# Skip term of a Mamba-2 stage moved from VectorE into a diagonal matmul on TensorE, with normalisation, B/C silu and the matmul order rearranged

**Profiler page.** How to read it: one execution, slowest core, us unless ns; L and a number is a source line. 1 busy time by engine, 2 the same in 40 slices (tenths; PEclk the granted TensorE clock), 3 DMA queues, 4 the chain that set the end, 5 groups by cost and what they waited for, 6 DMA issues and landing times. The chain is left out here.

```text
span 1250.6 us, 22581 instructions
## 1 busy us (share of the span) xinstructions
PE 1117.0 (89%) x7986; PEld 931.1 (74%) x7986; DVE 770.3 (62%) x2353; ACT 650.1 (52%) x1287; POOL 429.0 (34%) x475
## 2 busy tenths in 40 slices
PE   4899999996799999992999999999998369999996
PEld 3667777774699999991777777777776249999996
DVE  3577777773265646433578778778776436566534
ACT  2577777772243434431757657657664024454542
POOL 1355555553241411105354454454332235111101
PEclk9799999999699999995999999999999569999998
DMA  3200000001210000001000000000000111000000
GB/s 82 66 1 0 0 0 0 0 1 34 60 43 1 1 2 1 1 1 42 9 2 26 1 1 26 1 2 1 1 2 1 35 42 60 1 10 1 10 1 18
DMA packets 23626, 18.36 MB, mean 15 GB/s; under 512 B 3400, under 2 KB 22384, under 8 KB 23536
## 3 DMA queue, kind: packets, MB, share of 16 engines
q1 hardware_dynamic: 23536, 17.19, 4.6%
HBM read 16.13 MB, written 1.05 MB: 14 GB/s over the span
## 5 line engine op out<-in xcount | busy, mean ns | idle before, releaser
L625 DVE SCALAR_TENSOR_TENSOR tokens_a<-ps,gates,tokens_a 128x128 f32<-128x128 f32 x512 | 144.1, 344 | 213.6 <-PE ps L521 210.9
L313 POOL TENSOR_TENSOR probs<-probs,rden 128x1024 f32<-128x1024 f32 x64 | 121.3, 1895 | 145.1 <-DVE rden L291 145.1
L418 POOL TENSOR_TENSOR norm<-norm,neg_half 128x4 f32<-128x4 f32 x36 | 36.6, 1018 | 360.0 <-DVE norm L414 360.0
L551 ACT ACTIVATE tokens_b<-ps,cols 128x512 f32<-128x512 f32 x128 | 81.1, 684 | 124.9 <-PE ps L513 124.9
L551 ACT ACTIVATE f_hidden<-ps,cols 128x512 f32<-128x512 f32 x128 | 81.1, 684 | 100.3 <-PE ps L513 100.3
L521 PEld LDWEIGHTS ps<-f_W,f_hidden 128*128 128x128 f32 x1024 | 123.9, 191 | 5.4 <-ACT f_hidden L551 0.4
L521 PEld LDWEIGHTS ps<-e_W,tokens_b 128*128 128x128 f32 x1024 | 124.0, 192 | 5.0
L242 ACT ACTIVATE probs<-ps,nm 128x256 f32<-128x256 f32 x256 | 118.3, 481 | 13.3 <-DVE nm L285 13.3
L521 PE MATMUL ps<-f_W,f_hidden 128*128 128x128 f32 x1024 | 124.5, 275 | 0.0
L521 PE MATMUL ps<-e_W,tokens_b 128*128 128x128 f32 x1024 | 124.4, 275 | 0.0
L235 ACT COPY probsT<-ps 128x1024 f32<-128x1024 f32 x64 | 64.8, 1013 | 70.2 <-PE ps L207 70.1
(11 more groups left out here) (229 smaller groups left out, 2665.8 us busy)
## 6 DMA issues: line engine op xcount, KB each, us to landing
e_W<-in_L_ffn_w_dram SPq DMA_DIRECT2D x32, 128.0 KB, 2.3
f_W<-in_L_ffn_w_dram SPq DMA_DIRECT2D x32, 128.0 KB, 2.4
m_cw<-in_L_attn_conv_w_dram SPq DMA_DIRECT2D x4, 768.0 KB, 4.1
in_all<-in_L_attn_in_w_dram SPq DMA_DIRECT2D x1, 1288.0 KB, 7.2
x_all<-in_L_attn_X_dram SPq DMA_DIRECT2D x4, 256.0 KB, 3.6
out_dram<-x_all SPq DMA_DIRECT2D x4, 256.0 KB, 2.3
Wq<-in_L_attn_Wq_dram SPq DMA_DIRECT2D x1, 512.0 KB, 5.1
Wpost<-in_L_attn_Wpost_dram SPq DMA_DIRECT2D x4, 128.0 KB, 5.2
```

The source lines that it names most:

```text
L313: g.tensor_tensor(slot, slot, rden[:, j1 % 4, :].rearrange("p (w o) -> p w o", o=1).broadcast_to([P, W, 256]), ALU.mult).then_inc(s["n_rea ...
L551: last = a.activation(self.mem.hidden[:, k % 2, h, :], self.H[:, k % 2, h, :], self.func, bias=self.bias_of(n, h))
L625: last = v.scalar_tensor_tensor(out=acc[:, t, :], in0=self.Y[:, j % 2, t * P:(t + 1) * P], scalar=self.gates(of)[:, t, gate:gate + 1], in1 ...
```

**Old kernel.**

| what | value |
|---|---|
| time, median of 3 runs (lowest to highest) | 1254.6 us (1252.33 to 1255.31) |
| the profiled execution: time, span in the profile | 1252.33 us, 1250.6 us |
| busy over the span: TensorE matmul, VectorE, ScalarE, GpSimd | 89%, 62%, 52%, 34% |
| busy in 760 to 800 us, inside the Mamba stage: the same engines | 38.77, 32.25, 25.07, 16.08 us of 40 |

**Computes.**

```python
def _mamba2(x, ...):                     # x is the layernorm of the residual, times ln_w, plus ln_b
    zxbcdt = einsum('bld,de->ble', x, in_w)
...
    xBC = silu(conv)                     # causal convolution over 4 tokens, with bias
    xs = xBC[..., :D_INNER].reshape(Bb, L, NHEADS, HEADDIM)      # 4 heads of 64
    Bm = xBC[..., D_INNER:D_INNER + D_STATE]                     # 64 wide
    Cm = xBC[..., D_INNER + D_STATE:]                            # 64 wide
...
    def step(h, t_in):
        h = h * dA_t[:, :, None, None] + dBx_t[..., None] * B_t[:, None, None, :]
        y = einsum('bhpn,bn->bhp', h, C_t)
...
    y = y + Dp[None, None, :, None] * xs                         # the skip term
    y = y.reshape(Bb, L, D_INNER)
    y = y * silu(z)
    y = y * rsqrt(mean(y * y, axis=-1) + EPS) * norm_w
    return einsum('ble,ed->bld', y, out_w)
for i in range(4):
    x = x + _mamba2(_layernorm(x, ln_w[i], ln_b[i]), ...)
```

**Modification.** Four things are changed, all in the Mamba stage.

- The skip term is no longer added by VectorE. Eight diagonal 128 x 128 matrices (`diagD`, one per layer and half of the channels) are made once ahead of the stage, and `product` begins with two fp32 matmuls of 256 columns that put `diagD` times `xs` into the same PSUM bank in which the rest is accumulated. `gated` becomes one multiplication of that bank by the gate, and the bank is free for the next pair when `y2_ready` comes.
- Normalisation moves from four ScalarE instructions (and one small VectorE instruction for their bias) to four VectorE `tensor_scalar` instructions, behind `weights`.
- The silus of B and C become one over 128 partitions; VectorE then copies C down to partitions 0 to 63, and the matmul of `begin` waits for that copy.
- TensorE's order changes: `output` comes before `carried`, and in the second pair X1's convolution comes behind `carried` instead of ahead of it.

```diff
--- before.py
+++ after.py
@@ -1011,6 +1011,9 @@
         for hh in range(2):
             rows = slice(64 * hh, 64 * hh + 64)
             link(v.tensor_copy(mem.Dcol[rows, :, c], raw[rows, 2, :, 2 * c + hh]))
+    for l in range(L):
+        for c in range(2):
+            link(v.tensor_scalar(mem.diagD[:, l, c, :], mem.ident[:], mem.Dcol[:, l, c:c + 1], None, ALU.mult))


 RESET, NO_LIMIT = -30000.0, -1e30
@@ -1091,8 +1094,8 @@
     s = {n: mem.sem("m_" + n) for n in (
         "cw_in prep_step wx_ready bn merged var_ready rstd_ready xn_ready xT_mm xnT_sb xh_sb xl_sb conv_mm silu_sb dt_mm "
         "x4_ready ax_ready u_ready a_ready cu_mm cu_sb aT_mm high_sb low_sb blk_ready blkU_ready ab_mm scan_ready carry_mm g_mm "
-        "g21_sb e_ready xs_mm dtx_ready dtxw_ready M_ready M21_ready y_mm skip_ready y2_ready sq_ready sum_ready so_mm ms_ready rs_ready "
-        "x_done shift_ready dt_step pads").split()}
+        "g21_sb e_ready xs_mm dtx_ready dtxw_ready M_ready M21_ready y_mm y2_ready sq_ready sum_ready so_mm ms_ready rs_ready "
+        "x_done ct_ready dt_step pads").split()}

     def unit_tiles(M):
         return 4 * (M % 4)
@@ -1143,8 +1146,8 @@
                                      m.blkA[:, half * 512:half * 512 + 512], start=True, stop=True)
                 last.then_inc(s["ab_mm"], 1)
                 wait(pe, s["M_ready"], g)
-                B, C = m.B[:, M % 2, :], m.C[:, M % 2, :]
-                pe.wait_ge(s["silu_sb"], 5 * M + BC + 1)
+                B, C = m.BC[0:64, M % 2, :], m.CT[:, M % 2, :]
+                pe.wait_ge(s["ct_ready"], M + 1)
                 t0, t1 = slice(p * 256, p * 256 + P), slice(p * 256 + P, p * 256 + 256)
                 for i, (rows, cols) in enumerate(((t0, t1), (t0, t0), (t1, t1))):
                     at_ = (256, 0, P)[i]
@@ -1232,15 +1235,18 @@
                 par, l = g % 2, M // 4
                 pe.wait_ge(s["M21_ready"], g + 1)
                 pe.wait_ge(s["dtxw_ready"], g + 1)
-                wait(pe, s["skip_ready"], 2 * g)
+                wait(pe, s["y2_ready"], g)
                 dtx, dtxw, Mx, M21 = m.dtx[:, par, :], m.dtxw[:, par, :], m.M[:, par, :], m.M21[:, par, :]
+                for c in range(2):
+                    pe.matmul(Yp[:, c * 256:c * 256 + 256], mem.diagD[:, l, c, :], m.xs[:, M % 2, c, p * 256:p * 256 + 256],
+                              start=(c == 0), stop=False)
                 for c in range(2):
                     for i in range(2):
                         for hh in range(2):
                             h = 2 * c + hh
                             pe.matmul(Yp[64 * hh:64 * hh + 64, c * 256 + i * P:c * 256 + i * P + P],
                                       dtx[:, i * 256 + h * 64:i * 256 + h * 64 + 64],
-                                      Mx[:, h * 256 + i * P:h * 256 + i * P + P], start=(c == 0 and i == 0), stop=False)
+                                      Mx[:, h * 256 + i * P:h * 256 + i * P + P], start=False, stop=False)
                     for hh in range(2):
                         h = 2 * c + hh
                         last = pe.matmul(Yp[64 * hh:64 * hh + 64, c * 256 + P:c * 256 + 256], dtxw[:, h * 64:h * 64 + 64],
@@ -1258,18 +1264,19 @@
                         conv(U, BC)
                     if p == 1 and exists(U):
                         conv(U, Z0)
-                        conv(U, X1)
-                        pe.wait_ge(s["low_sb"], U + 1)
+                    if g >= 1:
+                        if p == 1 and exists(U):
+                            pe.wait_ge(s["low_sb"], U + 1)
+                        output(g - 1)
                     if M >= 0:
                         carried(g, p)
-                    if g >= 1:
-                        output(g - 1)
                     if p == 0 and exists(U):
                         conv(U, X0)
                         decay_ends(U, g)
                     if p == 0 and exists(U + 1):
                         tokens_across(U + 1)
                     if p == 1 and exists(U):
+                        conv(U, X1)
                         conv(U, Z1)
                     if p == 1 and exists(U + 1):
                         steps_of(U + 1, g)
@@ -1294,20 +1301,8 @@
                     a.activation(m.gT[:, par, int(part == Z1), :], shared(part, U), ACT.Silu).then_inc(s["silu_sb"], 1)
                 else:
                     bias = at["conv_b"][:, (U // 4) * 3 + chunk(part):(U // 4) * 3 + chunk(part) + 1]
-                    src = shared(part, U)
-                    if part == BC:
-                        a.activation(m.B[:, par, :], src[0:64, :], ACT.Silu, bias=bias[0:64, :])
-                        a.activation(m.C[:, par, :], src[64:P, :], ACT.Silu, bias=bias[64:P, :]).then_inc(s["silu_sb"], 1)
-                    else:
-                        a.activation(m.xs[:, par, chunk(part), :], src, ACT.Silu, bias=bias).then_inc(s["silu_sb"], 1)
-
-            def normalise(U):
-                base = unit_tiles(U)
-                a.wait_ge(s["shift_ready"], U + 1)
-                wait(a, s["xT_mm"], U)
-                for q in range(4):
-                    a.activation(m.xn[:, q, :], xm[:, base + q, :], ACT.Identity, bias=m.shift[:, q:q + 1],
-                                 scale=m.rstd[:, q:q + 1]).then_inc(s["xn_ready"], 1)
+                    out = m.BC[:, par, :] if part == BC else m.xs[:, par, chunk(part), :]
+                    a.activation(out, shared(part, U), ACT.Silu, bias=bias).then_inc(s["silu_sb"], 1)

             def tokens_out(U):
                 src, lnw, lnb = shared(XT, U), at["ln_w"][:, U // 4:U // 4 + 1], at["ln_b"][:, U // 4:U // 4 + 1]
@@ -1326,8 +1321,6 @@
                         a.activation(m.eu[:], m.ax[:], ACT.Exp, scale=-1.0).then_inc(s["u_ready"], 1)
                     if M >= 0:
                         exponentials(g)
-                    if p == 0 and exists(U + 1):
-                        normalise(U + 1)
                     if p == 0 and exists(U):
                         silu(U, BC)
                         silu(U, X0)
@@ -1436,19 +1429,16 @@
                 v.wait_ge(s["y_mm"], g + 1)
                 v.wait_ge(s["silu_sb"], 5 * M + 5)
                 wait(v, s["so_mm"], g - 1)
-                for c in range(2):
-                    v.scalar_tensor_tensor(out=m.yD[:, c, :], in0=m.xs[:, M % 2, c, p * 256:p * 256 + 256],
-                                           scalar=mem.Dcol[:, M // 4, c:c + 1], in1=Yp[:, c * 256:c * 256 + 256],
-                                           op0=ALU.mult, op1=ALU.add).then_inc(s["skip_ready"], 1)
-                v.wait_ge(s["skip_ready"], 2 * g + 2)
-                v.tensor_tensor(blocks(m.y2[:, par, :], 2), m.yD[:], m.gT[:, M % 2, :, p * 256:p * 256 + 256],
+                v.tensor_tensor(blocks(m.y2[:, par, :], 2), blocks(Yp, 2), m.gT[:, M % 2, :, p * 256:p * 256 + 256],
                                 ALU.mult).then_inc(s["y2_ready"], 1)

-            def shift(U):
+            def normalise(U):
+                base = unit_tiles(U)
                 v.wait_ge(s["rstd_ready"], U + 1)
-                wait(v, s["xn_ready"], 4 * U)
-                v.scalar_tensor_tensor(out=m.shift[:], in0=m.mv[:, :, 0], scalar=-1.0, in1=m.rstd[:], op0=ALU.mult,
-                                       op1=ALU.mult).then_inc(s["shift_ready"], 1)
+                wait(v, s["xT_mm"], U)
+                for q in range(4):
+                    v.tensor_scalar(m.xn[:, q, :], xm[:, base + q, :], m.mv[:, q, 0:1], m.rstd[:, q:q + 1],
+                                    ALU.subtract, ALU.mult).then_inc(s["xn_ready"], 1)

             for x in (m.xh, m.xl):
                 for n in range(2):
@@ -1461,14 +1451,14 @@
                         decays_split(U)
                     if M >= 0:
                         begin(g, M, p)
-                    if p == 0 and exists(U + 1):
-                        shift(U + 1)
                     if p == 0 and exists(U):
                         softplus(U)
                     if g >= 1:
                         mean_square(g - 1)
                     if M >= 0:
                         weights(g)
+                    if p == 0 and exists(U + 1):
+                        normalise(U + 1)
                     if g >= 1:
                         residual(g - 1)
                     if p == 1 and exists(U + 2):
@@ -1476,6 +1466,9 @@
                     if p == 1 and exists(U + 1):
                         steps_in(U + 1)
                         tokens_low(U + 1)
+                    if p == 1 and exists(U):
+                        v.wait_ge(s["silu_sb"], 5 * U + 1)
+                        v.tensor_copy(m.CT[:, U % 2, :], m.BC[64:P, U % 2, :]).then_inc(s["ct_ready"], 1)
                     if M >= 0:
                         gated(g, M, p)
             mean_square(PAIRS - 1)
@@ -1593,7 +1586,7 @@
         mem.upto, mem.after = mem.sb("upto", [P, P]), mem.sb("after", [P, P])
         mem.limit = mem.sb("limit", [P, 8, P])
```

(6 more changed lines are left out.)

**Estimate beforehand.** The prediction took TensorE to bound the Mamba stage: 1254.6 us plus 29 for the added matmuls less 18 of returned waits gives nearly 1266 us. It forecast 1265 us, range 1248 to 1280.

**Outcome.** Slower: a run takes 0.56% more time than it did.

The changed kernel takes 1261.7 us (median of 7 runs, 1257.09 to 1262.55) against 1254.6 us (7 runs, 1252.33 to 1256.31): 1.0056 times the time before, 95% interval 1.0045 to 1.0067. It is slower by 7.1 us. The forecast was 1265 us.

A forecast was written before the change was run, and what follows sets the result against it.

The forecast's parts named there:

- TensorE bounds the stage: Mamba stage: TensorE's matmuls busy 38.77 of 40 us at full clock, so added work lengthens it unless TensorE's waits go.
- The matmuls add 0.9 us per pair, 29 us: TensorE, Mamba stage: two new fp32 matmuls of 256 columns cost 0.9 us per pair, 29 us for 32 pairs.
- Two thirds of 27 us of waits come back, 18 us: TensorE's waits for scan, silu's bank, decay exponentials and Z1's bank total 27 us; about two thirds, 18 us, should return.
- TensorE's waits for the scan and for Z1's bank: Mamba stage: the new order should end TensorE's waits of 7.8 us for the scan and 6.9 us for Z1's bank.
- those for the silu of B and C (6.5 us) and for the decay exponentials (5.9 us): TensorE's waits of 6.5 us for the silu's bank and 5.9 us for exponentials; the lighter ScalarE should end most.
- way to end faster: All 27 us of waits go; shorter gate and earlier output end short semaphore waits, 13 us more: nearly 1244 us.
- Neither engine sets the pace: VectorE and ScalarE, Mamba stage: their changed work counts only through TensorE waits it ends; VectorE's additions about equal its removals.
- come late, just when TensorE asks for them: Mamba stage: normalised tiles now come late from VectorE when TensorE needs them; no separate time given.

**Why the prediction was right, and in which steps it was not.**

The prediction said 1265 us, range 1248 to 1280, most likely slower. It was 1261.7 us. The direction and most of the size were right; how the returned time was accounted for was not.

The main cause: the change puts two fp32 matmuls of 256 columns per pair on TensorE, which paces the stage. The changed kernel with only these two matmuls left out took 1233.0 us, 28.7 us less than with them. The new order of TensorE's tasks returns the larger part of the rest: made alone, on the kernel before, it gave 1237.7 us, 16.8 us less. With the order and the skip term's move together and nothing else changed the kernel took 1254.9 us, the time before. The last 6.8 us, nearly the whole measured loss of 7.1 us, come with the rest: the normalisation moved from ScalarE to VectorE, the single silu of B and C, and the copy of C. That the kernel is slower at all is thus due to both: the matmuls use up what the order returned, and the other moves add the loss. Those moves with the new order, but without the matmuls, would not have helped either: with the skip term kept on VectorE the kernel took 1265.1 us.

- **TensorE bounds the stage: right.** With the order and the matmuls alone the matmul rows are busy for 40.00 of 40 us at full clock in 760 to 800 us. The Trainium skill (Perfetto Trace Analysis, Identifying the Most-Contended Engine) holds matmul busy time no good measure of how near TensorE is to its limit, and asks for its share of peak arithmetic and the busy share of the weight loads. The trace agrees that the two differ: the changed kernel's weight loads are busy for 33.35 of 40 us in this stretch, where they were for 31.18.
- **The matmuls add 0.9 us per pair, 29 us: right.** The size was taken from four fp32 matmuls of 128 columns, whose weight loads take 0.97 us; measured were 28.7 us, or 0.90 us per pair, with VectorE's work kept the same.
- **Two thirds of 27 us of waits come back, 18 us: near in size, wrong in its account.** With the two matmuls left out, the rest of the change had returned 1254.6 - 1233.0 = 21.6 us. The prediction expected the new order to end TensorE's waits for the scan and for Z1's bank (14.7 us together), and the lighter ScalarE to end most of those for the silu of B and C (6.5 us) and for the decay exponentials (5.9 us). The order alone ended the first two, but for 1.3 us, and the one for the silu too, with ScalarE's work unchanged. That it returned 16.8 us, near the 14.7, is partly luck: the output projection of the pair before (`output`), now asked for earlier, waited for 16.6 us where it had waited for 3.6. The wait for the exponentials hardly moved: 5.4 us with the order alone, 4.3 with order and matmuls and ScalarE unchanged, 4.4 in the changed kernel. So no return of the lighter ScalarE is seen. What came back beyond the order is seen at VectorE's shorter gate, which the prediction counted only in its way to end faster: the new waits in front of `output` fell from 16.6 us to 4.0 in the kernel without skip term and matmuls, and to 3.4 in the one with order and matmuls alone, while they were still 9.4 us with the skip term on VectorE and all else changed. This goes most of the way to say why, on top of the order, moving the skip term cost 17.2 us and not 28.7.
- **"Neither engine sets the pace": the step that failed.** The prediction treated what goes onto VectorE and what leaves it as an even trade that counts only through the waits that it ends. It also opens waits, since VectorE makes its results in one fixed order. With the skip term put back on VectorE and the rest of the change kept, the kernel took 1265.1 us, 32.1 us more than with no skip term at all, and TensorE waited for normalised tiles in 14 of the 16 units. VectorE's busy share does not tell the two apart: in 760 to 800 us it was 34.33 us in this kernel and 34.72 us in the one without skip term. The normalisation, the single silu and the copy of C cost 27.4 us with the skip term on VectorE (1265.1 against 1237.7 us) and 6.8 us with it on TensorE (1261.7 against 1254.9 us).
- **Normalised tiles "come late, just when TensorE asks for them": named, but given no time.** Of the moves' 6.8 us the profiled executions show two parts. At the first pair TensorE stood idle for 2.24 us for these tiles; the granted clock was then 0.56 from 620 to 625 us and 0.76 in the next 5 us, where it had been 1.00 in the kernel before, and the first gate came 5.2 us later, counted from the stage's start. With these first tiles made one turn earlier the clock stayed at 1.00 and the first gate started at 622.2 instead of 626.9 us, but the median fell by only 1.9 us, to 1259.8. Later, TensorE waited for 0.73 or 0.74 us in each of five units, 3.7 us together. In each of the five a normalising instruction took about 1.16 us instead of 0.34, beside a GpSimd subtraction, and the other units of the loop had no such wait. How the 6.8 us of the medians divide between the two parts stays open, since no run removed the second.

In steps that were each measured: the order alone, -16.8 us; from there to no skip term at all, with the other moves made, 1233.0 - 1237.7 = -4.7 us, which is the shorter gate's return less the cost of the moves; the two matmuls, +28.7 us. That is 7.2 us against 7.1 measured. The two things that the sum of the forecast left out, the return of the shorter gate and the cost of the late tiles, go opposite ways, so that it came within 4 us is in part luck. It is an account of single steps taken in one order; in another order the shares differ, as the skip term's move alone shows, which cost 14.1 us.

The Trainium skill (Perfetto Trace Analysis, Optimizing Scalar/DVE Operations) says that of operations either engine can do VectorE is the faster where it has a performance mode for them, but that with VectorE saturated moving some to ScalarE may pay. No row tells the mode. By the median a normalising instruction took 341 ns on VectorE and 482 ns on ScalarE, but by the mean of 640 to 900 us 457 and 482 ns, since some are slowed. And VectorE was not saturated (31.43 of 40 us), yet the kernel with normalisation and silus left to ScalarE was 6.8 us faster.

**What to carry to other kernels.**

Where the pacing engine is busy for 97% of a stage, work put onto it costs nearly its full time unless something else in the same change removes its waits; price the two apart, since here the reordering alone was worth 16.8 us and the rest of the change took all of it back. An engine at 80% whose instructions stand in one fixed queue is not free: look at which of its results the pacing engine asks for next, and put nothing in front of that one. Its busy share is no guide to this: at 34.3 and 34.7 of 40 us two kernels here lay 32.1 us apart. A wait in the rows can be claimed only once, and the order that ends it may open another, as `output` did here.

**What the runs showed of the hardware.**

- One wait of TensorE of 2.24 us, at the first pair of the changed kernel, was followed by the lower of the two clocks (1.2 instead of 2.4 GHz): the four weight loads of the diagonal took 1.40 us there and 0.73 us later on at full clock, and the time from their first to the next one behind them 2.06 and 1.07 us. With the two matmuls left out the same wait was 2.23 us and the granted clock from 620 to 625 us 0.50; with the tiles made earlier there was no such wait and the clock was 1.00. The Trainium skill (TensorE: Matmul & The Clock Gate, Part 1) has the clock set by how busy the array has lately been, at these two levels; the trace agrees.
- A normalising instruction on VectorE took 1.15 to 1.17 us instead of its usual 0.34 us in 5 of 64 cases, in each of the four kernels that have it on VectorE: the changed one, the one with the skip term back on VectorE, the one with no skip term and the one with the first tiles made earlier. In all 20 cases a GpSimd subtraction of the weight preparation ran, and no normalising instruction beside that subtraction was short. One case, of the kernel with the skip term back on VectorE (VectorE's row, then GpSimd's):

```profile
719.31 1.15 DVE L1439 TENSOR_SCALAR m_xn<-tokens_a,m_mv,m_rstd 128x128 f32<-128x128 f32 x1
```

```profile
719.39 0.99 POOL L1490 TENSOR_TENSOR m_Wl<-m_cw,m_Wh 128x384 fp32r<-128x384 f32 x1
```

  The Trainium skill (SBUF — State Buffer, SBUF: two separate sides) describes a pair of SBUF ports that VectorE, in some of its modes or with two inputs in SBUF, and GpSimd share, and that one instruction holds as a whole. VectorE's instruction ends 0.08 us behind GpSimd's, which fits; its row also starts 0.08 us ahead of GpSimd's, and no row tells its mode. No run took the GpSimd instruction away, so this cause is argued and not shown. On ScalarE the slowest of the 64 normalising instructions took 494 ns.
